# A gated cross-attention block on one core: the opening of batch 0 reordered

## The chip, the cores and the metric

The kernel runs on one core of a Trainium2 chip. A core has five engines that run their own instruction streams and meet only at semaphores: TensorE (PE in the profile; its weight loads are PEld), VectorE (DVE), ScalarE (ACT), GpSimd (POOL) and SyncE (SP), which here only issues DMA transfers. Any of SyncE, ScalarE and GpSimd can issue transfers; so far SyncE issues all of them. The metric is the device time of one execution in microseconds, the median over runs.

## The reference, cut to what matters

```python
# x (4, 512, 256), context (4, 1601, 256), mask (512, 1601) int32, all else float32
q = layernorm(x) @ Wq + bq                       # one head of width 256
k = context @ Wk + bk
v = context @ Wv + bv
s = where(mask == 0, -1e9, (q @ k.T) / 4)        # the same mask for the four batches
x = x + tanh(g_x) * ((softmax(s) @ v) @ Wo + bo)
h = gelu(layernorm(x) @ ternary(W1).T + b1)      # 1024 wide
x = x + tanh(g_f) * (h @ ternary(W2).T + b2)
# ternary(w): round(w / mean|w|) clipped to -1, 0, 1
```

## The kernel before, in words

The four batches run one after the other. The weights are folded first: M = Wq Wk^T / 4 and Wvo = Wv Wo, so that the queries are multiplied by M and the scores are taken straight against the context; the attention output is context-wide and is multiplied by Wvo. What the biases add to a score per query row (the row terms r) is a product of the normed x with a vector U, made by DVE. Products that need accuracy are done in three parts from a high and a low half of each operand (`_hi`, `_lo`). For everything that passes through a PSUM bank `e_ps`, PE fills the bank, ScalarE writes the high half (`high`, line 742) and DVE subtracts to get the low half (`low`, lines 887 and 892) and frees the bank (`e_free`). There are four such banks (`EB`), used in turn, and two for scores (`SB`).

The order of the opening is written out by hand in `PRO` (line 72). WqT and WkT are transposed weights (line 476), M is their product (line 580), UC holds U and the bias constants (line 591; it waits for `rep_ready`, which DVE's `replicate` of bk gives), X0 and X1 are the transposed normed x, Q0 and Q1 the queries (line 481), C0 to C7 the transposed context, S1 the mean of |W1|, WvT and Wvo the value weights, bvo the output bias. PE, ScalarE and DVE each walk through the same list in program order. `PRO_SCORES` (line 75) says behind which entries the scores 0 to 7 (two row tiles of four column chunks) are made: PE (line 481), ScalarE adds r (line 758), DVE adds the mask bias and takes the row maximum (line 942). A score waits until the score two before it has been taken by DVE.

DVE's part of the opening, beyond low halves: the layer norm of x behind WkT (lines 953 to 991) with `replicate(0, bkc)` inside it, the four `row_terms` and `publish_r` behind C1 (lines 1000 and 1009; ScalarE waits for `r_ready` ahead of score 0, and SyncE waits for it ahead of the next x), four conversions of the int32 mask into a bf16 bias (`mask_to_bias`, line 1033), and the first two comparisons of the ternary rounding (lines 1050 and 1055). ScalarE's part, beyond high halves: the sum of |W1| behind score 1 (line 780), the first exponentials behind score 4 (line 766).

GpSimd sets constants and the identity, waits for the context of batch 0, casts it to its high half in four pieces (line 459), subtracts for the low half (`split_context`, line 426), and then does the last two steps of the ternary rounding for each of four weight halves (`ternarise`, lines 433 and 435), each of which waits for DVE's comparison. `c_split` counts the low halves: PE's products with the context wait for it piece by piece from the first attention product on, and SyncE waits for the fourth before it loads the next batch's context into the same buffer `raw` (line 332). SyncE's queue goes on from there to W2 (line 392).

SyncE issues the opening's loads in this order: Wq, Wk, x, bk, bq, the context (two transfers), mask 0 and 1, the gates, bv, Wv, Wo, bo and b2, b1, mask 2, W1, mask 3. After the opening, batch 0 goes on with scores 8 to 15, then the attention products, then the feed-forward part. Batches 1 to 3 use the same code, without the ternary work.

## Time and profile before

| what | before |
|---|---|
| median of the runs | 334.97 us (334.91, 334.97, 338.26) |
| profiled execution: span from its first to its last instruction | 333.3 us, 1.7 less than the median; its own device time is not among the results |
| PE busy | 297.8 us (89%) |
| DVE busy | 263.5 us (79%) |
| ScalarE busy | 176.1 us (53%) |
| GpSimd busy | 81.9 us (25%) |
| share of the chain that ended last | PE 54%, DVE 27%, issue 12%, ACT 5%, DMA 1% |
| moved by DMA | 19.84 MB, mean 60 GB/s |

The busy shares are means over the whole program. The chain of waits is followed back from the last instruction: at each step to what released it. "Issue" is time in which an engine waited for nothing that the profile shows. The change touches the first 60 us or so, and there the shares differ from these.

### The profile page before, as it was taken

The numbers are of one execution on the slowest core, as the hardware profiler recorded it, in microseconds if no ns is written. First come the engines' busy times: TensorE is split into PE (matmuls) and PEld (weight loads), VectorE is DVE, ScalarE is ACT, GpSimd is POOL, SyncE is SP. The second block draws the span as 40 slices with busy tenths as digits, with TensorE's granted clock in tenths as the row PEclk, the third lists the DMA queues.
The fourth block names the chain that finished last, engine by engine and source line by source line (L and its number), as shares of the span: only waits on it lengthen the run. The fifth ranks groups of instructions, "written<-read, shape, count | busy, mean of one in ns | idle before, by whom it ended". The sixth has DMA issues, their size and how long they took to land.

```text
span 333.3 us, 6301 instructions
## 1 busy us (share of the span) xinstructions
PE 297.8 (89%) x2126; PEld 283.1 (85%) x2126; DVE 263.5 (79%) x786; ACT 176.1 (53%) x345; POOL 81.9 (25%) x70
## 2 busy tenths in 40 slices
PE   3947879989699979999999889999999889999785
PEld 3736769889599979999999789999999789999775
DVE  3799799999997997897577986877769977635775
ACT  1324663744126957774438675854349577811522
POOL 1480053205351381210010750300011913001020
PEclk9986997999999999999999999999999999999999
DMA  7996050030000001810000004600000003000000
GB/s 194 354 283 234 2 176 24 3 123 2 0 2 0 2 32 45 280 33 2 2 2 0 1 33 134 221 0 0 0 0 0 32 0 94 3 2 1 0 33 31
DMA packets 18351, 19.84 MB, mean 60 GB/s; under 512 B 2708, under 2 KB 17560, under 8 KB 18328
## 3 DMA queue, kind: packets, MB, share of 16 engines
q1 hardware_dynamic: 18328, 19.55, 18.6%
q8 instruction: 13, 0.21, 0.3%
q14 instruction: 10, 0.08, 0.1%
HBM read 17.45 MB, written 2.10 MB: 59 GB/s over the span
## 4 chain that ended last, share of the span: by engine, by line
PE 54%; DVE 27%; issue 12%; ACT 5%; DMA 1%; DVEq 0%; SPq 0%; ACTq 0%
PE acc L649 18%; PE s_ps L481 12%; PE e_ps L476 10%; PE e_ps L481 6%; PE acc L675 6%; DVE pt_lo L1123 5%; DVE pt_hi L1121 4%; DVE pt_lo L892 3%; ACT hid L799 1%; DVE tmp L1055 1%; DVE junk L1000 1%; PE e_ps L580 1%; ACT probs L766 1%; DVE xT_lo L892 1%; PE e_ps L591 1%
## 5 line engine op out<-in xcount | busy, mean ns | idle before, releaser
L758 ACT ACTIVATE s_ps<-s_ps,r_now 128x402 f32<-128x402 f32 (+1 forms) x64 | 36.3, 569 | 49.4 <-PE s_ps L481 43.9
L649 PE MATMUL acc<-pt_hi,c_hi 128*128 128x256 f32 (+1 forms) x208 | 62.3, 300 | 0.0
L649 PE MATMUL acc<-pt_hi,c_lo 128*128 128x256 f32 (+1 forms) x208 | 58.7, 282 | 0.0
L649 PE MATMUL acc<-pt_lo,c_hi 128*128 128x256 f32 (+1 forms) x208 | 58.7, 282 | 0.0
L481 PE MATMUL s_ps<-cT_hi,qT_hi 128*128 128x400 f32 (+1 forms) x128 | 48.9, 382 | 7.5 <-DVE cmax L942 4.9
L942 DVE CUSTOM_DVE_ANT_0 probs<-s_ps,mbias 128x402 f32<-128x402 f32 (+1 forms) x64 | 36.5, 570 | 13.2 <-issue 13.0
L452 POOL TENSOR_TENSOR xr<-xr,tb 128x256 f32<-128x256 f32 x16 | 13.7, 876 | 132.5 <-DVE xn L991 132.5
L481 PE MATMUL s_ps<-cT_hi,qT_lo 128*128 128x400 f32 (+1 forms) x128 | 45.2, 353 | 0.0
L481 PE MATMUL s_ps<-cT_lo,qT_hi 128*128 128x400 f32 (+1 forms) x128 | 45.0, 352 | 0.0
L892 DVE TENSOR_TENSOR pt_lo<-e_ps,pt_hi 128x512 fp32r<-128x512 f32 (+1 forms) x64 | 36.6, 585 | 9.6 <-ACT pt_hi L742 8.1
L742 ACT ACTIVATE pt_hi<-e_ps 128x512 fp32r<-128x512 f32 (+1 forms) x64 | 31.5, 509 | 17.5 <-PE e_ps L476 17.5
L675 PE MATMUL acc<-w2T,pt_hi 128*128 128x256 f32 x128 | 33.6, 298 | 7.8 <-DVE pt_lo L1123 7.7
L649 PEld LDWEIGHTS acc<-pt_lo,c_hi 128*128 128x128 f32 (+1 forms) x208 | 39.7, 191 | 0.1
L649 PEld LDWEIGHTS acc<-pt_hi,c_hi 128*128 128x128 f32 (+1 forms) x208 | 39.6, 190 | 0.1
L649 PEld LDWEIGHTS acc<-pt_hi,c_lo 128*128 128x128 f32 (+1 forms) x208 | 39.5, 190 | 0.0
L426 POOL TENSOR_TENSOR c_lo<-raw,c_hi 128x1024 fp32r<-128x1024 f32 (+1 forms) x16 | 33.6, 2124 | 2.8 <-ACT c_hi L774 2.8
L799 ACT ACTIVATE hid<-e_ps,b1c 128x256 f32<-128x256 f32 x64 | 26.5, 475 | 14.8 <-PE e_ps L481 13.1
L675 PEld LDWEIGHTS acc<-w2T,pt_hi 128*128 128x128 f32 x128 | 24.1, 188 | 11.4 <-DVE pt_lo L1123 10.7
L481 PEld LDWEIGHTS s_ps<-cT_hi,qT_hi 128*128 128x128 f32 x128 | 25.0, 196 | 10.0 <-DVE cmax L942 6.9
L766 ACT ACTIVATE probs<-probs,nmax 128x1024 f32<-128x1024 f32 (+1 forms) x32 | 30.7, 960 | 3.5 <-DVE nmax L948 3.5
L481 PE MATMUL e_ps<-xT_hi,w1T 128*128 128x256 f32 x128 | 31.6, 285 | 0.8 <-DVE xT_lo L892 0.8
L476 PE MATMUL e_ps<-ident,probs 128*128 128x128 f32 (+1 forms) x208 | 31.9, 273 | 0.0
(129 smaller groups left out, 681.9 us busy)
## 6 DMA issues: line engine op xcount, KB each, us to landing
raw<-in_ctx_dram SPq DMA_DIRECT2D x4, 1536.0 KB
mask_i<-in_mask_SxS_ik_dram SPq DMA_DIRECT2D x4, 800.5 KB, 8.6
xl<-in_x_dram SPq DMA_DIRECT2D x4, 512.0 KB, 4.7
xr<-in_x_dram SPq DMA_DIRECT2D x4, 512.0 KB, 6.3
out_dram<-xr SPq DMA_DIRECT2D x8, 256.0 KB, 2.1
w1raw<-in_L_ffn_W_dram SPq DMA_DIRECT2D x1, 1024.0 KB, 8.4
w2raw<-in_L_ffn_W_dram SPq DMA_DIRECT2D x1, 1024.0 KB, 4.8
raw<-in_ctx_dram SPq DMA_DIRECT2D x4, 65.0 KB
```

What stands on the lines that cost most here:

```text
L426: nc.gpsimd.tensor_tensor(c_lo[0:n, k, :], raw[0:n, k, :], f32(c_hi[0:n, k, :]), ALU.subtract).then_inc(c_split, 1)
L476: return nc.tensor.transpose(out_, in_, ident[0:n, 0:n])
L481: ins = nc.tensor.matmul(ps, l, r, start=start and i == 0, stop=stop and i == len(parts) - 1)
L649: ins = nc.tensor.matmul(acc[h][:, d * D:(d + 1) * D], l, r, start=k == 0 and d == 0 and i == 0, stop=k == KT - 1 and d == DC - 1 and i == ...
L675: ins = nc.tensor.matmul(acc[h][:, (t % 2) * D:(t % 2 + 1) * D], part[:, f, q], w2T[:, f, :], start=f == 0 and t % 2 == 0 and j == 0, stop ...
L742: nc.scalar.activation(pick(dst), psum_view(bank, rows, width, parts), ACT.Identity, bias=bias, scale=scale).then_inc(e_hi, 1)
L758: nc.scalar.activation(s_ps[c % SB][:, 0:w], s_ps[c % SB][:, 0:w], ACT.Identity, bias=r_now[:, t:t + 1]).then_inc(s_biased, 1)
L766: nc.scalar.activation(v, v, ACT.Exp, bias=nmax[:, t:t + 1], accum_out=sums[:, t, h:h + 1]).then_inc(exp_done, 1)
L799: ins = nc.scalar.activation(hid[:, i % 4, j * D:(j + 1) * D], e_ps[at.bank(name)][:, j * D:(j + 1) * D], ACT.Gelu, bias=b1c[:, f:f + 1])
L892: ins = nc.vector.tensor_tensor(pick(dlo), ps, hi, ALU.subtract)
L942: nc.vector.tensor_tensor_reduce(probs[:, t % 2, k], s_ps[c % SB][:, 0:w], mbias[:, t, k], 1.0, MASKED, ALU.add, ALU.max, cmax[:, t % 2, c ...
L1123: nc.vector.tensor_tensor(pt_lo[dst], src, f32(pt_hi[dst]), ALU.subtract).then_inc(e_free, 1)
```

## The change

SyncE keeps Wq and Wk and then loads the small vectors, the masks and the rest; x and the two parts of the context are issued by ScalarE as its first instructions. ScalarE copies WqT and WkT out of PSUM, which DVE did. GpSimd converts the masks: 0 and 1 ahead of the context's casts, 2 and 3 behind them. Its subtractions for the low half of batch 0's context move into the ternary work: two behind the first weight half, two behind the second. PE runs nine products of the identity with ones into a bank that is not used yet. In `PRO`, Q1 comes ahead of C2; the row terms come behind Q1 instead of C1; scores 0 and 1 come behind C3 and C5 instead of C5 and C7; the replication of bk comes behind the layer norm.

```diff
--- before.py
+++ after.py
@@ -69,10 +69,12 @@
 
 
 
-PRO = ["WqT", "WkT", "M", "UC", "X0", "X1", "C0", "C1", "Q0", "C2", "Q1", "C3", "C4", "C5", "C6",
+PRO = ["WqT", "WkT", "M", "UC", "X0", "X1", "C0", "C1", "Q0", "Q1", "C2", "C3", "C4", "C5", "C6",
        "C7", "S1", "WvT", "Wvo", "bvo"]
 
-PRO_SCORES = {"C5": [0], "C7": [1, 2, 3, 4], "S1": [5], "WvT": [6, 7]}
+PRO_SCORES = {"C3": [0], "C5": [1], "C7": [2, 3, 4], "S1": [5], "WvT": [6, 7]}
+
+WARM = 9
 
 
 SCORE = {n: [f"T{n - AHEAD}"] for n in range(AHEAD, NS)}
@@ -322,18 +324,17 @@
 
         block = stack.enter_context(nc.Block())
 
+        def load_x(queue, dst, b, done):
+            queue.dma_start(dst[:], of(xv, b, "b p t d -> (b p) t d")).then_inc(done, 16)
+
+        def load_context(queue, b):
+            queue.dma_start(raw[:, 0:KT - 1, :],
+                            of(cfull, b, "b p t d -> (b p) t d")).then_inc(raw_loaded, 16)
+            queue.dma_start(raw[0:KREM, KT - 1, :],
+                            of(crem, b, "b p d -> (b p) d")).then_inc(raw_loaded, 16)
 
         @block.sync
         def _(sp):
-            def load_x(dst, b, done):
-                sp.dma_start(dst[:], of(xv, b, "b p t d -> (b p) t d")).then_inc(done, 16)
-
-            def load_context(b):
-                sp.dma_start(raw[:, 0:KT - 1, :],
-                             of(cfull, b, "b p t d -> (b p) t d")).then_inc(raw_loaded, 16)
-                sp.dma_start(raw[0:KREM, KT - 1, :],
-                             of(crem, b, "b p d -> (b p) d")).then_inc(raw_loaded, 16)
-
             def load_weight(i, w, done):
                 sp.dma_start(wraw[:, i, :, :], w.rearrange("(c p) n -> p c n", p=P)
                              ).then_inc(done, 16)
@@ -345,18 +346,16 @@
 
             load_weight(0, Wq, qk_loaded)
             load_weight(1, Wk, qk_loaded)
-            load_x(xl, 0, xl_loaded)
             load_column(bkc, bk, qk_bias_loaded)
             load_column(bqc, bq, qk_bias_loaded)
-            load_context(0)
+            for i, g in enumerate((g_x, g_f)):
+                sp.dma_start(graw[:, i:i + 1], g.partition_broadcast(P)
+                             ).then_inc(bias_loaded, 16)
+            load_column(bvc, bv, bias_loaded)
             for t in range(TT):
                 sp.dma_start(mask_i[:, t, :], mask[t * P:(t + 1) * P, :]
                              ).then_inc(mask_loaded[t], 16)
                 if t == 1:
-                    for i, g in enumerate((g_x, g_f)):
-                        sp.dma_start(graw[:, i:i + 1], g.partition_broadcast(P)
-                                     ).then_inc(bias_loaded, 16)
-                    load_column(bvc, bv, bias_loaded)
                     load_weight(2, Wv, vo_loaded)
                     load_weight(3, Wo, vo_loaded)
                     for dst, src in ((tb1, bo), (tb2, b2)):
@@ -375,17 +374,17 @@
                         sp.wait_ge(r_ready, 1)
                     else:
                         sp.wait_ge(e_full, at.base(len(MID), len(FIRST), len(PRO)))
-                    load_x(xl, b + 1, xl_loaded)
+                    load_x(sp, xl, b + 1, xl_loaded)
                 if not at.first:
 
                     sp.wait_ge(out_stored, b * (16 * 2))
-                load_x(xr, b, xr_loaded)
+                load_x(sp, xr, b, xr_loaded)
                 if not at.last:
 
                     sp.wait_ge(c_split, 4 * b + 4)
                     if at.first:
                         sp.wait_ge(e_full, len(PRO))
-                    load_context(b + 1)
+                    load_context(sp, b + 1)
                 if at.first:
 
                     sp.wait_ge(e_full, at.use("A3") + 1)
@@ -418,9 +417,14 @@
                                     channel_multiplier=1).then_inc(const_ready, 1)
             pool.wait_ge(const_ready, 5)
 
-            def split_context(b):
-
-                for piece in range(4):
+            def mask_to_bias(t):
+                pool.wait_ge(mask_loaded[t], 16)
+                nc.gpsimd.tensor_scalar(mbias[:, t, :], mask_i[:, t, :], 0, MASKED, ALU.is_equal,
+                                        ALU.mult).then_inc(mask_ready, 1)
+
+            def split_context(b, pieces=range(4)):
+
+                for piece in pieces:
                     k, n = key_tiles(piece)
                     pool.wait_ge(c_hi_ready, 4 * b + (piece + 1))
                     nc.gpsimd.tensor_tensor(c_lo[0:n, k, :], raw[0:n, k, :], f32(c_hi[0:n, k, :]),
@@ -436,10 +440,16 @@
 
             def batch(b):
                 at = Batch(b)
-                split_context(b)
                 if at.first:
-                    for half in range(4):
-                        ternarise(half)
+
+                    ternarise(0)
+                    split_context(b, range(2))
+                    ternarise(1)
+                    split_context(b, range(2, 4))
+                    ternarise(2)
+                    ternarise(3)
+                else:
+                    split_context(b)
 
                 pool.wait_ge(e_free, PRO.index("bvo") + 1)
                 pool.wait_ge(xr_loaded, 16 * b + 16)
@@ -453,10 +463,14 @@
                     ins.then_inc(x1b_ready, 1)
 
 
+            mask_to_bias(0)
+            mask_to_bias(1)
             pool.wait_ge(raw_loaded, 32)
             for piece in range(4):
                 k, n = key_tiles(piece)
                 nc.gpsimd.tensor_copy(c_hi[0:n, k, :], raw[0:n, k, :]).then_inc(c_hi_ready, 1)
+            mask_to_bias(2)
+            mask_to_bias(3)
             batch(0)
             with pool.Fori(1, BATCH - 1) as b:
                 batch(b)
@@ -618,6 +632,9 @@
             def prologue():
 
                 pe.wait_ge(const_ready, 5)
+
+                for _ in range(WARM):
+                    nc.tensor.matmul(acc[0][:, 0:P], ident[:], ones[:], start=True, stop=True)
                 for i, name in enumerate(PRO):
                     exchange(i, name, i % EB, 0)
                     for n in PRO_SCORES.get(name, []):
@@ -841,7 +858,15 @@
                 elif name[0] != "F":
                     one(at, name)
 
+            load_x(act, xl, 0, xl_loaded)
+            load_context(act, 0)
             for i, name in enumerate(PRO):
+                if name in ("WqT", "WkT"):
+
+                    act.wait_ge(e_full, i + 1)
+                    nc.scalar.activation(wT[:, i, :, :],
+                                         e_ps[i % EB][:].rearrange("p (e r) -> p e r", e=DC),
+                                         ACT.Identity).then_inc(e_free, 1)
                 if name == "Q0":
 
                     act.wait_ge(e_free, PRO.index("UC") + 1)
@@ -897,10 +922,9 @@
                 kind, i = name[0], int(name[1:]) if name[1:].isdigit() else 0
                 dve.wait_ge(e_full, count + 1)
                 ps = e_ps[bank]
-                if name in ("WqT", "WkT", "WvT"):
-                    w = ("WqT", "WkT", "WvT").index(name)
+                if name == "WvT":
                     ins = nc.vector.tensor_copy(
-                        wT[:, w, :, :], ps[:].rearrange("p (e r) -> p e r", e=DC))
+                        wT[:, 2, :, :], ps[:].rearrange("p (e r) -> p e r", e=DC))
                 elif name == "UC":
                     nc.vector.tensor_copy(U[:], ps[:, 0:D])
                     ins = nc.vector.tensor_scalar(uc[:], ps[:, D:D + 3], SCALE, None, ALU.mult)
@@ -1028,11 +1052,6 @@
                         scalar=gain[:, t:t + 1], in1=xr[:, t, :], op0=ALU.mult, op1=ALU.add)
                 ins.then_inc(e_free, 1)
 
-            def mask_to_bias(t):
-                dve.wait_ge(mask_loaded[t], 16)
-                nc.vector.tensor_scalar(mbias[:, t, :], mask_i[:, t, :], 0, MASKED, ALU.is_equal,
-                                        ALU.mult).then_inc(mask_ready, 1)
-
             def sum_of_w2(half):
                 dve.wait_ge(w2_loaded, 16)
                 nc.vector.tensor_reduce(wsum[:, half:half + 1], w2raw[:, half, :], AX.X, ALU.add,
@@ -1067,33 +1086,27 @@
             for i, name in enumerate(PRO):
                 if by_act(name):
                     low(i, pro_hi(name), name, i % EB, 0)
-                else:
+                elif name not in ("WqT", "WkT"):
                     take(i, name, i % EB)
                 if name == "WkT":
                     dve.wait_ge(xl_loaded, 16)
                     ln_stats(xl)
-                    dve.wait_ge(qk_bias_loaded, 32)
-                    dve.wait_ge(const_ready, 5)
-                    replicate(0, bkc)
                     ln_seed()
                     ln_round(0)
                     ln_round(1)
                     ln_apply(xl, xl, xn_ready)
-                if name == "C1":
+                    dve.wait_ge(qk_bias_loaded, 32)
+                    dve.wait_ge(const_ready, 5)
+                    replicate(0, bkc)
+                if name == "Q1":
                     dve.wait_ge(e_free, PRO.index("UC") + 1)
                     row_terms(0)
                     publish_r()
-                if name == "Q1":
-                    mask_to_bias(0)
                 for n in PRO_SCORES.get(name, []):
 
                     if n % NCH == 0:
                         dve.wait_ge(mask_ready, n // NCH + 1)
                     mask_scores(0, n)
-                    if n == 0:
-                        mask_to_bias(1)
-                    if n in (3, 4):
-                        mask_to_bias(n - 1)
                     if n == 6:
                         ternary_above(0)
                     if n == 7:
```

## Rows read from the trace of the kernel before

**Rows 1.** windows of the whole span: stage, length, busy time by engine, clock, DMA share, GB/s
```profile
0.00:25.70 25.70, 14.58 (x68) 12.07 (x68) 18.10 (x48) 6.29 (x10) 12.01 (x18) 0.95 0.92 282
...
25.70:44.90 19.20, 16.66 (x82) 14.84 (x83) 16.25 (x50) 11.10 (x21) 0.52 (x1) 0.89 0.26 86
...
44.90:62.00 17.10, 13.98 (x79) 13.12 (x79) 16.32 (x39) 9.86 (x23) 9.01 (x4) 0.90 0.31 97
```

**Rows 2.** timeline, PE: start us, duration us, instruction, count [idle before <- releaser]
```profile
4.50 1.94 PE L476 MATMUL e_ps<-ident,wraw 128*128 128x128 f32 x8 [4.50 <-DMA wraw<-in_L_xattn_Wk_dram]
...
7.22 3.78 PE L580 MATMUL e_ps<-wT 128*128 128x256 f32 x8 [0.78 <-DVE wT L902]
...
10.80 1.91 PE L591 MATMUL e_ps<-wT,rep 128*128 128x256 f32 x4
...
13.12 1.03 PE L591 MATMUL e_ps<-bqc,wT 128*128 128x1 f32 x8
...
41.51 1.89 PE L580 MATMUL e_ps<-wraw,wT 128*128 128x256 f32 x8
```

**Rows 3.** timeline, DVE: the layer norm's first and last rows
```profile
7.16 1.41 DVE L953 BATCH_NORM_STATS2 stats<-xl 128x6 f32<-128x256 f32 x4
...
11.54 1.38 DVE L991 TENSOR_SCALAR xl<-xl,mv,rs 128x256 f32<-128x256 f32 x4
```

**Rows 4.** timeline of 12 to 28 us, and the summary of line 1000
```profile
12.89 3.35 POOL L459 CAST c_hi<-raw 128x1024 fp32r<-128x1024 f32 x4 [11.38 <-DMA raw<-in_ctx_dram]
...
16.21 7.75 POOL L426 TENSOR_TENSOR c_lo<-raw,c_hi 128x1024 fp32r<-128x1024 f32 x4
...
L1000 DVE CUSTOM_DVE_ANT_0 junk<-xl,U,uc x16: 475/481/6510, 17.7 to 227.9; 128x256 bf16<-128x256 f32 x16
...
20.25 0.69 ACT L742 ACTIVATE qT_hi<-e_ps,uc 128x512 fp32r<-128x512 f32 x1 [0.59 <-PE e_ps L481]
...
26.51 1.97 PE L476 MATMUL e_ps<-ident,raw 128*128 128x128 f32 x8 [5.86 <-DVE qT_lo L887]
```

**Rows 5.** timeline of 45 to 52 us, DVE and GpSimd
```profile
45.26 1.66 DVE L911 TENSOR_SCALAR tb<-tb,tg 128x256 f32<-128x256 f32 x1
...
46.84 2.50 DVE L912 TENSOR_SCALAR tb<-tb,tg 128x256 f32<-128x256 f32 x1
...
46.85 2.35 POOL L435 TENSOR_TENSOR w1raw<-w1raw,tmp 128x1024 f32<-128x1024 f32 x1
...
51.48 0.74 DVE L1050 TENSOR_SCALAR tmp<-w1raw,thr 128x1024 f32<-128x1024 f32 x1
```

**Rows 6.** timeline, SyncE's queue, and a window of 7.2 to 11 us
```profile
3.83 3.25 SPq L334 DMA_DIRECT2D raw<-in_ctx_dram  x1
...
7.20:11.00 3.80, 3.78 (x9) 3.07 (x10) 3.48 (x21) 0.00 (x0) 0.00 (x0) 1.00 1.06 360
```

**Rows 7.** summary of line 1033, landings of the mask, timeline of ScalarE
```profile
L1033 DVE TENSOR_SCALAR mbias<-mask_i x4: 986/987/995, 27.6 to 37.9; 128x1601 bf16<-128x1601 int32 x4
...
DMA to landing us min/median/max: 7.5/8.6/9.8
...
32.17 1.90 ACT L780 ACTIVATE w1abs<-w1raw 128x2048 f32<-128x2048 f32 x1
```

**Rows 8.** timeline of 101 to 116 us, GpSimd and DVE
```profile
101.44 1.43 POOL L452 TENSOR_TENSOR xr<-xr,tb 128x256 f32<-128x256 f32 x2 [5.00 <-DVE xn L991]
...
114.10 1.99 POOL L452 TENSOR_TENSOR xr<-xr,tb 128x256 f32<-128x256 f32 x2 [11.23 <-DVE xn L991]
...
114.39 1.11 DVE L1123 TENSOR_TENSOR pt_lo<-hid,pt_hi 128x512 fp32r<-128x512 f32 x1
```

**Rows 9.** timeline of 57 to 72 us, GpSimd, SyncE's queue and DVE
```profile
57.81 2.40 POOL L435 TENSOR_TENSOR w1raw<-w1raw,tmp 128x1024 f32<-128x1024 f32 x1
...
65.57 0.37 SPq L392 DMA_DIRECT2D w2raw<-in_L_ffn_W_dram  x1
...
71.45 1.20 DVE L1038 TENSOR_REDUCE wsum<-w2raw 128x1 f32<-128x1024 f32 x1
```

## The prediction

> **What bounds the kernel now.** I read the stage windows first: they say who is busy where. Up to 25.7 us, which is the copy that publishes the first row terms, PE is busy 14.58 us and DVE 18.10; from there to the end of the low half of Wvo (44.9) the two are close, 16.66 and 16.25 of 19.20; from 44.9 to 62 DVE is busy 16.32 of 17.10 [rows 1]. So batch 0 runs on DVE, and a microsecond that DVE loses there is lost to the program. From 98 us on the two kernels are the same code.
>
> Then the timeline of the opening. PE starts when Wk lands and takes 3.78 us for the eight matmuls of M, where the same kind of eight take 1.89 at 41.5: the opening runs at the lower of the clock's two levels (1.2 GHz) [rows 2]. The layer norm on DVE starts when x has landed, 7.16, and ends at 12.92, the two replications of bk inside it [rows 3].
>
> The largest hole comes next. GpSimd casts the context from 12.89 and subtracts from 16.21 to 23.96 without a gap. DVE's first row-term instruction starts at 17.7 and takes 6.51 us where the median of its kind is 0.48; it ends within 0.3 us after GpSimd. PE then waits 5.86 us for a low half of Q that DVE could not reach [rows 4]. An instruction of DVE with two SBUF inputs waits there for GpSimd. The same is seen at 45.26 and 46.84, where two small scalings of 128x256 take 1.66 and 2.50 us beside the ternary subtractions [rows 5].
>
> **The change, part by part.** The sum is made against the profiled execution (span 333.3 us); the median of the runs is 334.97, 1.7 above it, and I carry differences over unchanged.
>
> *Loads from two queues.* x was third in SyncE's queue and is now first in ScalarE's; so it can be issued about 1.0 us sooner (two issues of half a microsecond stood ahead). But the DMA engines' busy share is 1.06 at 360 GB/s between 7.2 and 11 us [rows 6]: bytes, not issues, set the landing. Wq, Wk and x are 1 MB whichever goes first. I take x at 6.3 us. Bounds: 5.3 (nothing in its way) and 7.4 (ScalarE's table load stands ahead of its issues, or SyncE's small loads, now ahead of the masks, take turns). The remainder load of the context held its issuing queue for 3.25 us [rows 6]; on ScalarE that would hold up the copy of WqT. It is covered: M would still end before the replication that UC waits for, and if the cover went it is at most 1 us. By the Trainium skill (DMA: Bandwidth & Descriptors, "Issuing engines are not separate DMA queues") a second issuing engine saves only issue time, as all transfers interleave on the same 16 engines. By it alone x would gain the 1.0 us of issue and the context would lose what the masks take.
>
> *Replication behind the norm.* From x landed to both done stays 5.76 us [rows 3], but UC, which could start at 10.80 [rows 2], now waits for 6.3 + 5.76 = 12.1. UC and its small products took from 10.80 to 14.15, the large ones at the slow rate; I take 2.6 (0.9 less for those at the full one is the end below, 3.35 the end above), so UC ends at 14.7 and not at 14.15: 0.5 us lost.
>
> *Weight copies on ScalarE, idle matmuls.* With Wk in at 5.0 (its landing starts PE at 4.50 now, and x shares the engines), the eight transposes, the 0.8 us to M's start and M end at 5.0 + 1.0 + 0.8 + 1.9 = 8.7 at the full clock, or 5.0 + 1.9 + 0.8 + 3.8 = 11.5 at the lower level [rows 2], both before 12.1. So neither the 0.1 us of the copies nor M's 1.89 us is on the path: the covering work is the norm. The nine idle matmuls cost at most nine times half of 0.47 us, 2.1 us from 1.6 on, before Wk has landed: nothing. They can give back up to 0.7 us in UC, in the bounds.
>
> *Context products and the split behind the ternary work.* Row terms now come after both Q. The high half of Q1 ends at 20.94 [rows 4]; without C2 in front (four transposes, a quarter of the eight's 1.97 at the lower rate: 0.5), with UC 0.5 late, and a low half of about 0.7 behind it, row terms start at 21.7 instead of 17.7. They take 8.0 - 6.03 = 1.95 us without the stall. Publication: 23.6 instead of 25.7, **gain 2.1 us**. Of the 6.03 us stall two thirds go to that waiting for Q1.
>
> *Masks on GpSimd.* DVE loses 4 x 0.987 = 3.95 us of conversion, all between 25.7 and 44.9 [rows 7]. Not all is gained. ScalarE's sum over W1 (1.90 [rows 7]) now stands directly behind score 1, ahead of the high halves of C6 and C7, and its two exponentials still stand ahead of score 5. Laid out score by score, two conversions stood on DVE ahead of a score that was ready, the other two were half hidden by ScalarE. I take **1.6 us**, bounds 0.5 and 3.95. On GpSimd a conversion costs 1.6 us by the rate of its cast (3.35 for 3.25 tiles of 1024 columns [rows 4]) to 3.8 by the rate of its subtraction; I take the near end, 2. The first masks landed 7.5 us or more behind their issue [rows 7], so mask 0 comes at 13 to 15, when DVE reads PSUM, which the trace shows unhindered. Mask 2 may land upon the row terms: **0.4 lost**, bounds 0 and 2.
>
> *The splits' new place.* Splits 0 and 1 now follow the second ternary subtraction with nothing between. Where GpSimd ran two additions back to back while DVE subtracted, DVE's row is 1.11 us and GpSimd's pair took 1.99 instead of 1.43: DVE came in between them [rows 8]. If it does so here, tb2's scaling ends at 49.3 as before, split 0 runs to 51.7, the ternary comparison at 51.48 waits 0.3 and the one after score 10 another 0.4: **0.7 lost**. Splits 2 and 3 (1.25 of the 3.25 tiles that took 7.75: 3.0 us) follow the second ternary step and end at 63.2, where DVE is at work on PSUM and the statistics: nothing.
>
> *Context 1 and W2.* The context buffer is now free at 63.2 (57.81 + 2.40 + 3.0) and not with the end of the opening, 18 us earlier, so its 1.6 MB go in front of W2, issued at 65.57. At 360 GB/s the 2.6 MB are in at about 71.8; DVE's sum over W2 starts at 71.45 [rows 9]. **0.5 lost**, bounds 0 and 2.
>
> Sum: -2.1 - 1.6 + 0.4 + 0.7 + 0.5 = -2.1, so 334.97 - 2.1 = **332.9 us**.
>
> **The rivals.**
>
> *Faster by over 1%.* x lands at 5.3, UC runs at the full clock, and all four conversions were on DVE's path: -2.1 - 1.0 - 0.7 - 3.95 + 0.7 + 0.5 = -6.55. The case runs from there to -3.3; its middle is -5.0, 330.0 us. For it: DVE is 0.85 busy between 25.7 and 44.9 [rows 1]. Against it: ScalarE's sum and exponentials, which do not shrink.
>
> *Slower: the port is not given up between back-to-back instructions.* The row of 6.51 us spans the ends of three subtractions and DVE did not get in once [rows 4]. If that is how it goes, tb2's scaling waits for both splits, 4.8 us instead of 0.7, and the casts, which now follow two mask conversions, or mask 2, hold the row terms for a further 2.4. Result: -2.1 + 4.1 + 2.4 = +4.4, 339.4 us. It turns the sign once DVE is held for 2.1 us more than in the forecast. Against it stand [rows 8], which recur in each batch. The Trainium skill (SBUF — State Buffer, "Who interferes with whom") says that whoever issues first gets the shared pair for the whole instruction and the other fully blocks; a hold of one instruction is the forecast, and the 6.51 us is more than that.
>
> *The first row term isn't slow for GpSimd.* It is the first of its kind in the program, and might pay for that. Then the stall only moves: -2.1 + 6.0 = +3.9, 338.9 us. Against it: it ends just after GpSimd does [rows 4], and a scaling that isn't the first of its kind is held in the same way [rows 5].
>
> **How the numbers follow.** Forecast (a gain too small to tell) 0.42, faster case 0.35, port kept 0.17, first use 0.06. About 1%, 3.3 us, is what a measurement tells from no change. The forecast's own spread, the bounds of its terms partly compensating, is 331.6 to 337. The range takes in most of the faster case and of the slower: 328.5 to 339.5, with some 0.1 left out on each side.
>
> **What would show it.** Right: row terms of 0.5 us each at about 22, publication at 23 to 24.5 us, no DVE conversion, the end of Wvo's low half at 41 to 42. The 1.6 fails if score 7 follows publication by more or less than some 15.5 us. tb2's scaling at 2.5 us and no more shows that DVE gets between; at 5 or above the rival. The last term is wrong if DVE's sum over W2 follows its predecessor without a wait. If x lands before 5.5 or UC ends before 14, the opening was priced too dear. A mask conversion inside the layer norm or the row terms, or a PE at half rate through Q0 and Q1, would make the forecast wrong from the start.

## The result and the profile after

The changed kernel takes **348.03 us**, median of 4 runs (346.92 to 350.5). The kernel before, run beside it on the same chip, takes 335.05. The ratio is 1.038, 95% interval 1.034 to 1.042: slower by 13 us. I had forecast 332.9, no change within what can be told, with a range of 328.5 to 339.5: the prediction is wrong. Ratios are of the fast executions alone: one that takes over 1.5% more than the fastest of its kernel is left out of them, as were two of the four of u_loads and one of the five of u_warm.

The profiled execution of after spans 348.7 us, against 333.3 before: 15.4 us more. It is the slowest of the four (350.50), 2.5 us above their median, so its losses add up to more than the 13 us. The copy that publishes the row terms, the low half of Wvo, the first sum over W2 and GpSimd's first addition in each batch mark the way:

| mark | before | after | difference |
|---|---|---|---|
| row terms published | 25.7 | 30.9 | +5.2 |
| low half of Wvo ends | 44.9 | 50.1 | +5.2 |
| sum over W2 starts | 71.45 | 80.13 | +8.7 |
| batch 0, 1, 2: tb1 added to xr | 93.65, 139.77, 210.79 | 102.70, 149.48, 218.98 | +9.0, +9.7, +8.2 |
| batch 3: the same | 279.90 | 295.40 | +15.5 |
| span | 333.3 | 348.7 | +15.4 |

So there are three losses: 5.2 us in the opening, 3.5 between Wvo and W2, and 7.3 between the marks of batches 2 and 3, in code that neither the diff nor the prediction touched.

The first two vary from trace to trace. In pad_dve, pad_front, front1, front2 and front16, which are the changed kernel with 1 to 16 tiny DVE instructions more, the row terms are published at 28.5 to 29.6 and the sum over W2 starts at 75.1 to 77.1: 2.8 to 3.9 and 3.6 to 5.7 us later than before.

The windows of after come first: stretch, length, busy time of PE, PE's weight loads, DVE, ScalarE and GpSimd, granted clock, DMA share, GB/s.

```profile
0.00:14.50 14.50, 11.15 (x58) 9.77 (x58) 6.52 (x30) 3.42 (x5) 0.94 (x10) 1.00 0.81 262
14.50:18.80 4.30, 0.07 (x2) 0.06 (x1) 1.29 (x2) 0.73 (x2) 2.71 (x1) 0.87 1.12 310
18.80:30.90 12.10, 9.64 (x42) 8.06 (x42) 6.87 (x17) 3.55 (x6) 12.10 (x6) 0.76 0.59 222
30.90:50.10 19.20, 16.33 (x68) 14.92 (x69) 11.23 (x43) 10.86 (x21) 12.01 (x4) 0.73 0.17 56
50.10:67.00 16.90, 13.15 (x72) 11.48 (x70) 16.83 (x35) 8.98 (x20) 13.82 (x7) 0.90 0.01 1
```

Between 14.5 and 18.8 PE does nothing (0.07 us), and from there to 50.1 its granted clock is 0.76 and 0.73 on average. It is not low throughout: 0.50 from 18 to 22, 1.00 from 26 to 30, 0.50 again from 34 to 38, and 1.00 from 42 on. The stage from publication to Wvo is 19.2 us long in both kernels, though DVE is busy in it for 11.23 us instead of 16.25 [rows 1].

The timeline of after, 5 to 31 us: start, duration, instruction, count, idle time before it and what ended it.

```profile
5.43 1.41 DVE L977 BATCH_NORM_STATS2 stats<-xl 128x6 f32<-128x256 f32 x4 [5.43 <-DMA xl<-in_x_dram]
8.59 1.99 PE L594 MATMUL e_ps<-wT 128*128 128x256 f32 x8 [0.69 <-ACT wT L867]
11.25 1.13 PE L605 MATMUL e_ps<-wT,rep 128*128 128x256 f32 x4 [0.67 <-DVE rep L1081]
16.09 11.23 POOL L422 TENSOR_SCALAR mbias<-mask_i 128x1601 bf16<-128x1601 int32 x2 [14.58 <-DMA mask_i<-in_mask_SxS_ik_dram]
18.77 1.09 PE L490 MATMUL e_ps<-ident,raw 128*128 128x128 f32 x4 [4.23 <-DMA raw<-in_ctx_dram]
26.75 0.48 DVE L1024 CUSTOM_DVE_ANT_0 junk<-xl,U,uc 128x256 bf16<-128x256 f32 x1
27.28 3.97 POOL L471 CAST c_hi<-raw 128x1024 fp32r<-128x1024 f32 x4
28.75 1.24 DVE L1024 CUSTOM_DVE_ANT_0 junk<-xl,U,uc 128x256 bf16<-128x256 f32 x1
30.05 0.87 DVE L1033 COPY r_now<-r_next 128x4 f32<-128x4 f32 x1
31.21 11.21 POOL L422 TENSOR_SCALAR mbias<-mask_i 128x1601 bf16<-128x1601 int32 x2
```

Up to UC this is better than forecast: x at 5.43, M at the full clock, UC from 11.25. Then PE has 4.23 us with nothing to do until the context lands at 18.77, where GpSimd's cast of it could start at 12.89 before [rows 4]. And a mask conversion on GpSimd lasts 5.6 us, where DVE took 0.987 [rows 7].

Of the chain of waits of after, the three pieces of PE's score products (start, duration):

```profile
32.16 2.37 PE s_ps L495 x6
34.74 2.10 PE s_ps L495 x6
37.66 4.24 PE s_ps L495 x12
```

Before, two of the four mask conversions stood in the chain here. Now the score products do, 8.7 us of them, six in 2.1 us or more where six took 1.91 and 1.38 in the chain of before.

The timeline from 52 to 83 us:

```profile
52.08 2.51 DVE L936 TENSOR_SCALAR tb<-tb,tg 128x256 f32<-128x256 f32 x1
54.40 4.79 POOL L430 TENSOR_TENSOR c_lo<-raw,c_hi 128x1024 fp32r<-128x1024 f32 x2
56.72 3.01 DVE L1069 TENSOR_SCALAR tmp<-w1raw,thr 128x1024 f32<-128x1024 f32 x1
72.28 0.38 SPq L391 DMA_DIRECT2D w2raw<-in_L_ffn_W_dram  x1
80.13 2.35 DVE L1057 TENSOR_REDUCE wsum<-w2raw 128x1 f32<-128x1024 f32 x2 [1.86 <-DMA w2raw<-in_L_ffn_W_dram]
82.62 0.98 PE L616 MATMUL e_ps<-wsum,ones 128*128 128x1 f32 x4 [3.06 <-DVE wsum L1057]
```

The ternary comparison takes 3.01 us instead of 0.74 [rows 5] and ends half a microsecond after the second split does; DVE then waits 1.86 us for W2, and PE 3.06 for the sum over it.

Last, the turn of DVE's loop between batches 1 and 2, on the timeline:

```profile
210.29 0.88 DVE L1144 SCALAR_TENSOR_TENSOR xr<-acc,tg,xr 128x256 f32<-128x256 f32 x2 [1.38 <-PE acc L692]
217.02 0.69 DVE L917 TENSOR_TENSOR pt_lo<-e_ps,pt_hi 128x512 fp32r<-128x512 f32 x1 [5.86 <-issue]
```

The windows of the same stretch:

```profile
211.00:219.00 8.00, 3.43 (x20) 3.10 (x20) 2.14 (x8) 2.42 (x5) 0.02 (x1) 0.79 0.70 214
219.00:226.00 7.00, 7.00 (x35) 6.71 (x35) 4.58 (x19) 3.05 (x7) 2.77 (x4) 0.75 0.53 180
```

And of the page's DMA queues the one that carries instructions (packets, MB, share of 16 engines):

```profile
q14 instruction: 15, 0.12, 0.1%
```

DVE does nothing for 5.86 us, and the profile shows nothing that it waits for. PE runs dry behind it, and then has the clock 0.75 for 7 us.

### The profile page after: what moved, and what is told of

It reads as the page before. It is cut to its first block, busy times and chain, and to the rows that moved or that the text cites. A ratio compares the mean times of both kernels' runs of the same rounds, so it can differ in the third digit from the quotient of the medians.

```text
span 348.7 us, 6336 instructions
## 1 busy us (share of the span) xinstructions
PE 308.9 (89%) x2144; PEld 293.8 (84%) x2144; DVE 255.5 (73%) x780; ACT 177.5 (51%) x347; POOL 104.8 (30%) x74
## 4 chain that ended last, share of the span: by engine, by line
PE 56%; DVE 20%; issue 10%; DMA 7%; ACT 5%; ACTq 0%; DVEq 0%
PE acc L666 19%; PE s_ps L495 14%; PE e_ps L490 10%; PE e_ps L495 7%; PE acc L692 6%; DVE pt_lo L1136 5%; DMA raw<-in_ctx_dram 5%; DVE pt_hi L1134 4%; DMA w2raw<-in_L_ffn_W_dram 2%; ACT hid L816 1%; DVE tmp L1069 1%; ACT probs L783 1%; DVE tmp L1074 1%; DVE pt_lo L917 1%; ACT L816 1%
## 5 line engine op out<-in xcount | busy, mean ns | idle before, releaser
L495 PE MATMUL s_ps<-cT_hi,qT_hi 128*128 128x400 f32 (+1 forms) x128 | 50.9, 398 | 14.4 <-DVE cmax L966 9.5
L666 PE MATMUL acc<-pt_hi,c_hi 128*128 128x256 f32 (+1 forms) x208 | 63.3, 304 | 0.0
L666 PE MATMUL acc<-pt_hi,c_lo 128*128 128x256 f32 (+1 forms) x208 | 59.5, 286 | 0.0
L666 PE MATMUL acc<-pt_lo,c_hi 128*128 128x256 f32 (+1 forms) x208 | 59.5, 286 | 0.0
L917 DVE TENSOR_TENSOR pt_lo<-e_ps,pt_hi 128x512 fp32r<-128x512 f32 (+1 forms) x64 | 36.6, 584 | 15.4 <-ACT pt_hi L759 8.2
L495 PE MATMUL s_ps<-cT_hi,qT_lo 128*128 128x400 f32 (+1 forms) x128 | 47.0, 367 | 0.0
L495 PE MATMUL s_ps<-cT_lo,qT_hi 128*128 128x400 f32 (+1 forms) x128 | 46.6, 364 | 0.0
L495 PEld LDWEIGHTS s_ps<-cT_hi,qT_hi 128*128 128x128 f32 x128 | 26.2, 205 | 17.7 <-DVE cmax L966 11.1
L666 PEld LDWEIGHTS acc<-pt_lo,c_hi 128*128 128x128 f32 (+1 forms) x208 | 40.5, 195 | 0.1
L666 PEld LDWEIGHTS acc<-pt_hi,c_hi 128*128 128x128 f32 (+1 forms) x208 | 40.4, 194 | 0.1
L666 PEld LDWEIGHTS acc<-pt_hi,c_lo 128*128 128x128 f32 (+1 forms) x208 | 40.3, 194 | 0.0
```

Of the source, the lines that this page charges most:

```text
L495: ins = nc.tensor.matmul(ps, l, r, start=start and i == 0, stop=stop and i == len(parts) - 1)
L666: ins = nc.tensor.matmul(acc[h][:, d * D:(d + 1) * D], l, r, start=k == 0 and d == 0 and i == 0, stop=k == KT - 1 and d == DC - 1 and i == ...
L917: ins = nc.vector.tensor_tensor(pick(dlo), ps, hi, ALU.subtract)
```

## The experiments

The runs stand in four groups by suspect, with the idle matmuls last. The kernel before was run beside each; its medians were 335.1 to 336.9, so kernels are compared by their ratio to it.

### The masks

**u_masks**: the changed kernel with the conversions back on DVE.

```diff
-            mask_to_bias(0)          # GpSimd, ahead of the casts; 2 and 3 behind them
-            mask_to_bias(1)
+                if name == "Q1": ... publish_r(); mask_to_bias(0)      # DVE
+                    if n == 0: mask_to_bias(1)
+                    if n in (3, 4): mask_to_bias(n - 1)
```

> The changed kernel with one part undone: the four mask conversions are back on DVE, mask 0 behind publish_r, mask 1 behind score 0, masks 2 and 3 behind scores 3 and 4. Theory L (loads: the context lands at 18.7 us instead of 12.9 because it shares the DMA engines with the masks, PE starves and turns cold): the landing is untouched, GpSimd's conversions of 5.6 us cost only the 2.4 us that the casts at 27.3 to 31.2 hold the row terms, and DVE gets 4 us of work back, half hidden: 346 to 349 us. Theory M (masks: 5.6 us conversions on GpSimd are what costs most): 339 to 342 us.

Measured: 338.15 us, ratio 1.006 (1.003 to 1.009). More than three quarters of the loss is gone, and the time lies below the range of either theory. Its timeline:

```profile
17.52 3.35 POOL L464 CAST c_hi<-raw 128x1024 fp32r<-128x1024 f32 x4 [16.00 <-DMA raw<-in_ctx_dram]
27.33 0.16 DVE L1024 COPY r_now<-r_next 128x4 f32<-128x4 f32 x1
```

The context is still late (17.52), publication is 3.4 us sooner than in the changed kernel, and DVE's idle time at the loop turn isn't there. So this one edit undoes two things at once, which the later runs take apart.

**b_masks**: the kernel before with only the conversions moved to GpSimd, two ahead of the casts and two behind.

> The kernel before with one part of the change: the four mask conversions on GpSimd, 0 and 1 ahead of the casts, 2 and 3 behind them. The conversions of 5.6 us stand in front of casts and of the subtractions of the context. Theory M: row terms at 17.7 wait for conversions and casts (to about 26 or later), publication at 30 or later instead of 25.7, plus the loop's 7 us by theory P as DVE has four instructions fewer: 345 to 350 us. If the loop's idle time is a matter of the new order and not of the four instructions: 338 to 342 us.

Measured: 343.09 us, ratio 1.019 (1.015 to 1.023): the move alone costs 6 us, a time in neither of the expected ranges. Its timeline:

```profile
15.38 11.23 POOL L423 TENSOR_SCALAR mbias<-mask_i 128x1601 bf16<-128x1601 int32 x2 [13.88 <-DMA mask_i<-in_mask_SxS_ik_dram]
17.49 2.31 DVE L1009 CUSTOM_DVE_ANT_0 junk<-xl,U,uc 128x256 bf16<-128x256 f32 x1
21.19 5.45 DVE L1018 COPY r_now<-r_next 128x4 f32<-128x4 f32 x1
...
40.98 8.07 DVE L1066 TENSOR_SCALAR rep<-ones,bvc 128x128 f32<-128x128 f32 x2
41.09 7.67 POOL L431 TENSOR_TENSOR c_lo<-raw,c_hi 128x1024 fp32r<-128x1024 f32 x4
```

A copy of 128x4 lasts 5.45 us and ends with the second conversion. Further on, the first of two replications, 0.24 us each otherwise, lasts 7.88 and ends just behind the four subtractions: DVE wasn't let in between any two of them. The loop turn has no idle time.

**forms**: the changed kernel with its four conversions in four forms. Three of the four row tiles get a wrong mask by it, so only the durations are read (one run, 348.50 us).

```diff
+                if t == 0: tensor_scalar(mbias, mask_i, 0, MASKED, is_equal, mult)
+                elif t == 1: tensor_scalar(mbias, mask_i, 0, None, is_equal)
+                elif t == 2: tensor_copy(mbias, mask_i)
+                else: tensor_scalar(mbias, mask_i.bitcast(F32), 0.0, MASKED, is_equal, mult)
```

> The changed kernel with its four mask conversions on GpSimd in four forms, output 128x1601 bf16 in all: mask 0 as it is (int32 in, is_equal and mult), mask 1 with is_equal alone, mask 2 a plain copy from int32, mask 3 with the input read as fp32 and both operations; so the mask that the scores get is wrong for three of the four tiles. Theory A (the int32 input is what makes 5.6 us): masks 0, 1 and 2 take about 5.6 us and mask 3 about 1.6 to 3 us. Theory B (the two operations are, each a pass of its own): 5.6, about 3, about 3, 5.6. Theory C (the 16-bit output is): all four 5.6. The time is only looked at: 345 to 351.

```profile
16.34 5.64 POOL L423 TENSOR_SCALAR mbias<-mask_i 128x1601 bf16<-128x1601 int32 x1 [14.84 <-DMA mask_i<-in_mask_SxS_ik_dram]
21.95 4.26 POOL L426 TENSOR_SCALAR mbias<-mask_i 128x1601 bf16<-128x1601 int32 x1
29.78 1.52 POOL L429 CAST mbias<-mask_i 128x1601 bf16<-128x1601 int32 x1
31.27 5.62 POOL L431 TENSOR_SCALAR mbias<-mask_i 128x1601 bf16<-128x1601 f32 x1
```

None of the three theories: a plain copy from int32 to bf16 runs at the rate of the cast (1.52 us), the comparison alone costs 4.26, the multiplication 1.4 more, and the input's type nothing. It is the arithmetic of this instruction that is slow on GpSimd, not the conversion. Other operations than these two were not tried.

### The loads

**u_loads**: the changed kernel with x, context, columns and gates back in their old order, all on SyncE's queue. **u_masks_loads**: the same and the conversions back on DVE.

```diff
-            load_x(act, xl, 0, xl_loaded)
-            load_context(act, 0)
...
             load_weight(1, Wk, qk_loaded)
+            load_x(sp, xl, 0, xl_loaded)
             load_column(bkc, ...); load_column(bqc, ...)
+            load_context(sp, 0)
```

> The changed kernel with one part undone: x and the context are issued by SyncE again, in the old order, ahead of the masks. Theory L: the context lands at about 13 us again, Q starts some 4 us sooner and at the full clock, 341 to 343 us. Theory M: the conversions of masks 0 and 1, 5.6 us each, now run from about 15 to 26 us, across the row terms at 21 to 22, which need the port: publication stays at 27 or later and the time stays at 345 to 348 us.

Measured: 349.06 us, ratio 1.026 (1.017 to 1.035). The four executions lie between 343.38 and 353.92, and the interval touches that of the changed kernel (1.034 to 1.042), so what the order of the loads is worth with the masks on GpSimd stays open. The trace is of the execution of 351.64. In it PE comes to the context at 18.61, no sooner than in the changed kernel, having waited 3.53 us for the replication, and the copy for publication lasts 5.82 us beside a conversion.

> The changed kernel with two parts undone: masks on DVE and the old order of loads on one queue. What is left is the order in PRO, the weight copies on ScalarE, the replication behind the norm, the idle matmuls and the split's new place. If loads and masks together are the loss, the opening is as fast as before or faster (publication at 23 to 24 us against 25.8), and only the split's place costs: 2.3 us in the ternary comparison and about 3 us at the sum over W2: 334 to 338 us. If the new order itself costs, 339 us or more.

Measured: 340.60 us, ratio 1.014 (1.008 to 1.020), slower than with the new loads (1.006), and in the range expected if the new order itself costs. Here the context is early (cast from 12.52), but the replication, now behind the norm, is late:

```profile
7.17 1.41 DVE L968 BATCH_NORM_STATS2 stats<-xl 128x6 f32<-128x256 f32 x4 [7.17 <-DMA xl<-in_x_dram]
13.76 2.07 PE L598 MATMUL e_ps<-wT,rep 128*128 128x256 f32 x4 [4.62 <-DVE rep L1077]
18.22 0.42 DVE L920 COPY U<-e_ps 128x256 f32<-128x256 f32 x1 [3.92 <-PE e_ps L598]
```

M ends at 9.1, PE waits 4.62 us for the replication, and UC then takes the time of the lower clock. The replication's new place is right only with x early.

**ctx_first** therefore keeps x on ScalarE's queue, puts the context back on SyncE's, ahead of the masks, and has the conversions on DVE.

```diff
             load_x(act, xl, 0, xl_loaded)
-            load_context(act, 0)
...
             load_column(bqc, bq, qk_bias_loaded)
+            load_context(sp, 0)
```

> The changed kernel with the mask conversion back on DVE (as in the run that undid the masks alone, 338.15 us) and with the context loaded by SP's queue ahead of Wv, Wo, W1 and the masks; x stays on ACT's queue. Theory A (the context came late, 17.5 instead of 12.9, because it shared the queues with the masks, and through it C0, the Q products at the lower clock and the publication): the context lands by 13.5, the Q products of the opening take 0.40 us each again, r_now is published at 23 to 24 instead of 27.3, and the time is 333.5 to 336. Theory B (the new order of products, row terms behind Q1, is what made the publication late): r_now at 26.5 or later, 337 to 339.

Measured: 335.68 us, ratio 0.997 (0.993 to 1.000); against u_masks (1.006) about 3 us less. Theory A holds. Its timeline:

```profile
12.50 3.35 POOL L465 CAST c_hi<-raw 128x1024 fp32r<-128x1024 f32 x4 [10.99 <-DMA raw<-in_ctx_dram]
21.64 0.48 DVE L1015 CUSTOM_DVE_ANT_0 junk<-xl,U,uc 128x256 bf16<-128x256 f32 x1
23.52 0.17 DVE L1024 COPY r_now<-r_next 128x4 f32<-128x4 f32 x1
```

This is the opening that the prediction described: row terms from 21.7, publication at 23.6. It comes about only without the masks in the context's way.

### The splits

**b_split**: the kernel before with only the splits moved behind the ternary steps.

```diff
-                split_context(b)
                 if at.first:
-                    for half in range(4): ternarise(half)
+                    ternarise(0); split_context(b, range(2))
+                    ternarise(1); split_context(b, range(2, 4))
+                    ternarise(2); ternarise(3)
```

> The kernel before with one part of the change: the subtractions of the context moved into the ternary work, two pieces behind the first weight half, two behind the second. The prediction's step: the first row term takes 0.5 us instead of 6.5, publication some 6 us sooner (19.7 us), of which the score stage gives back part, then 2.3 us lost in the ternary comparison and up to 3 us at the sum over W2: 330 to 333 us. If the first row term is slow because it is the first of its kind, publication stays at 25.7 and the time is 338 to 341 us.

Measured: **332.66 us, ratio 0.987 (0.984 to 0.991)**. It has the lowest time and ratio of all runs, and is faster than both kernels of the comparison.

```profile
16.75 0.48 DVE L1005 CUSTOM_DVE_ANT_0 junk<-xl,U,uc 128x256 bf16<-128x256 f32 x1
18.62 0.17 DVE L1014 COPY r_now<-r_next 128x4 f32<-128x4 f32 x1
...
43.22 4.81 POOL L426 TENSOR_TENSOR c_lo<-raw,c_hi 128x1024 fp32r<-128x1024 f32 x2
45.54 3.04 DVE L1055 TENSOR_SCALAR tmp<-w1raw,thr 128x1024 f32<-128x1024 f32 x1
```

The stall of 6.51 us [rows 4] is gone, not moved: the first row term takes 0.48. Publication is 6.9 us earlier, the end of Wvo's low half 6.0 (38.9), the sum over W2 2.9 (68.59): 3.1 us are given back on the way, with the comparison again held by a pair of splits and a wait of 1.48 us for W2.

**u_split**: the changed kernel with the splits back in front of the ternary work.

> The changed kernel with one part undone: GpSimd subtracts all four pieces of the context ahead of the ternary work. The subtractions then run behind mask 3, from 42.4 to 50 us. Theory S (the split's place costs 2.3 us in the ternary comparison, and by the late release of the context buffer 1.9 us of DVE's wait for W2): the sum over W2 starts without a wait, but the subtractions hold the comparisons at 46.9 and 48.3, some 3 us: 345 to 347 us. If the place of the split is the main loss, 341 us or less; if it is nothing, 348 us.

Measured: 349.32 us, ratio 1.038 (1.032 to 1.044), no difference. The splits then hold bvc's replications for 7.56 us and Wvo ends 5.6 us later; the sum over W2 starts at 80.2 all the same. In the changed kernel GpSimd reaches the splits only at 42, since the masks stand in front: the old place no longer hits the row terms, so leaving it no longer gains anything.

**new1** is an attempt at a better kernel from the one before: nine idle matmuls, x issued by ScalarE, splits behind publication but ahead of the ternary work, mask 0 converted ahead of publication and mask 1 behind score 2.

> The kernel before with nine idle matmuls first, x issued by ScalarE as its first instruction (the context stays in SyncE's queue ahead of the masks), GpSimd's subtractions of the context behind publish_r, mask 0 converted ahead of publish_r and mask 1 behind score 2. No instruction leaves DVE's stream. If x on its own queue and the port are what the change had right, publication comes at 17.5 to 19 us, the subtractions hold at most one conversion, and nothing is released later than before: 328 to 331 us. If the conversions are held by the subtractions: 332 to 334 us.

Measured: 333.45 us, ratio 0.990 (0.985 to 0.995): faster than before by 1%, but no better than b_split. Its norm's last four instructions took 2.84 us instead of 1.38, beside the cast, PE waited 3.34 us for them, and the row terms were published at 24.2, where I expected 17.5 to 19.

**split_w2**: b_split, and W2's load ahead of batch 1's context on SyncE's queue.

```diff
+                        sp.wait_ge(e_full, at.use("A3") + 1)
+                        sp.dma_start(w2raw[:], ...)
                     load_context(b + 1)
```

> The kernel before with the splits behind the first ternary work (332.66 us alone) and with W2 loaded ahead of batch 1's context on SP's queue, each still behind its own waits. Theory A (the sum over W2 comes late because W2 shares the bandwidth with the context ahead of it): W2's sum comes at 65 to 67 instead of 68.6, PE's wait of 2.7 for it goes, and the time is 329.5 to 331.5. Theory B (the sum is not on the path, since the next batch's context then comes late): 332 to 334.

Measured: 334.56 us, ratio 0.994 (0.990 to 0.997), slower than b_split. The sum over W2 did start 1.5 us sooner (67.11), but batch 1's context was issued at 61.7 instead of 58.9, and PE had a transpose of it ahead of the sum's product: it waited 3.9 us, and the product came at 72.85 instead of 71.08. This is theory B, though the time lies 0.6 us above its range.

### The loop turn

**pad_dve**: the changed kernel with four memsets of 128x1 on DVE where the conversions stood, each behind its wait for the mask, in a gate buffer four columns wider.

```diff
+            def padding(t):
+                dve.wait_ge(mask_loaded[t], 16)
+                nc.vector.memset(gate[:, NS + 6 + t:NS + 7 + t], 0.0)
```

> The changed kernel, masks still on GpSimd, with four 128x1 memsets added to DVE where its four mask conversions stood (each behind the same wait for the mask), so that DVE's stream ahead of its loop over batches 1 and 2 has as many instructions as before. In the three runs whose masks are on GpSimd DVE stands idle 5.9 to 6.1 us at the turn of its loop, waiting for nothing; in the three with masks on DVE it doesn't. Theory P (the length of the stream ahead of the loop decides on that idle time): it is gone here and the time falls by the 6 us and the matmuls at half rate behind it, 7 us in all: 340 to 342 us. Theory Q (the idle time follows from GpSimd's conversions themselves or from the later opening): 347 to 349 us.

Measured: 342.19 us, ratio 1.016 (1.012 to 1.020): by the ratios 7 us less than the changed kernel, for four instructions more. The masks still take 5.6 us each on GpSimd; the loop turn has no idle time.

**pad_front**: the four memsets at the very start of DVE's stream, without waits. **front1**, **front2**, **front16**: one, two and sixteen of them.

```diff
+            for t in range(4):
+                nc.vector.memset(gate[:, NS + 6 + t:NS + 7 + t], 0.0)
             for i, name in enumerate(PRO):
```

> The changed kernel with four memsets of 128x1 at the very start of DVE's stream, where DVE has nothing to do, and nothing else. Theory P (DVE's idle time of 5.9 us at its loop turn hangs on where the stream's code lies ahead of the loop, and on nothing that happens in the opening): the idle time is gone, the opening and the publication (30.9) stay as they were, and the time is 341.5 to 343.5. Theory Q (the four memsets of the earlier run helped by what they waited for, in the opening and score stage, and the idle time follows from the schedule): the idle time stays at 5 to 6 us and the time at 347 to 349.

Measured: 340.24 us, ratio 1.011 (1.004 to 1.017). Theory P holds for the idle time. The time is 1.3 us below its range, and publication came at 29.6, not 30.9. Its loop turn on the timeline:

```profile
208.51 0.87 DVE L1146 SCALAR_TENSOR_TENSOR xr<-acc,tg,xr 128x256 f32<-128x256 f32 x2 [1.38 <-PE acc L692]
209.50 0.69 DVE L917 TENSOR_TENSOR pt_lo<-e_ps,pt_hi 128x512 fp32r<-128x512 f32 x1
```

And its instruction queue:

```profile
q14 instruction: 10, 0.08, 0.1%
```

> The changed kernel with one 128x1 memset at the very start of DVE's stream instead of four. Theory R (the idle time at DVE's loop turn hangs on an exact placement, and any shift of the stream takes it away): no idle time over 1 us before DVE's first instruction of the turned loop at about 213, time 339 to 343. Theory S (a stream that is shorter than some length has it, whatever the exact place): still 5 to 6 us, time 346 to 349.

> The same with two memsets, DVE's stream then as long as that of the kernel before with its masks on GpSimd (782 executed instructions), which had no idle time. Theories R and S both: no idle time, time 339 to 343. If the idle time stays, neither count nor length of the stream decides it, but what is in it.

> The same with sixteen memsets. Theory R: it may be there or not, as the placement repeats or not; theory S: no idle time, time 339 to 343.

Measured, one run each: 340.68, 338.46 and 340.39 us, none with the idle time: theory R, one instruction of shift is enough. Over all traces the two marks go together: the five kernels whose DVE stream is as long as that of the changed kernel (it, u_split, u_loads, forms, u_warm) have an idle time of 5.9 to 6.1 us and 15 or 16 packets in that queue; the others and the kernel before have no such idle time and 10 packets.

The trace of front1 also shows the stage behind publication with the clock at 1.00 throughout. Of its chain of waits, the same three pieces of the score products:

```profile
29.75 1.35 PE s_ps L495 x6
31.50 1.32 PE s_ps L495 x6
34.23 2.46 PE s_ps L495 x12
```

And on its timeline, beside the last mask conversion:

```profile
40.18 1.95 DVE L1081 TENSOR_SCALAR rep<-ones,bvc 128x128 f32<-128x128 f32 x2
```

The products stand for 5.1 us instead of 8.7, but the replications take 1.95 instead of 0.48, and the stage from publication to Wvo is 17.9 us long instead of 19.2.

### The idle matmuls

**u_warm**: the changed kernel with WARM = 0.

> The changed kernel without its nine idle matmuls. Theory A (they give M the full clock, and that is all): M takes 3.7 to 3.9 instead of 1.99, UC comes up to 1.5 later, C0 still waits for the context until 18.7, and the time is that of the changed kernel, 347 to 349. Theory B (with PE idle from 14.5 to 18.8 anyway, they don't matter, but their absence shifts PE's or DVE's timing at the loop turn): 341 to 345.

Measured: 348.85 us, ratio 1.036 (1.031 to 1.041), no difference.

```profile
8.96 3.78 PE L594 MATMUL e_ps<-wT 128*128 128x256 f32 x8 [0.69 <-ACT wT L867]
19.23 1.94 PE L490 MATMUL e_ps<-ident,raw 128*128 128x128 f32 x8 [2.34 <-DMA raw<-in_ctx_dram]
```

M takes twice as long and UC starts 1.3 us later (12.53), but PE waits for the context all the same, 2.34 us instead of 4.23, and comes to it only 0.5 us later (19.23). Most of what they gain is lost to the next wait. This trace is of the execution of 354.00; further on it has the copy for publication at 5.82 us, as u_loads has.

## Why the prediction was wrong

**"Loads from two queues": the failing step in the opening.** I gave x a time (6.3; it was 5.43, near the bound of 5.3) and the context none. The consequence stood in one sentence beside the sum, drawn from the Trainium skill (DMA: Bandwidth & Descriptors, "Issuing engines are not separate DMA queues"): all transfers interleave on the same 16 engines, whichever engine issued them. The traces agree: behind x the context landed at 12.9 while it stood ahead of the masks, at 18.8 and 17.5 beside them, and at 12.5 once it stood ahead again. It had stood ahead of the four masks of 0.8 MB each and now shared the engines with them, on a path where [rows 6] already showed every DMA engine busy. Measured: some 3 us, ctx_first against u_masks.

**What PE does while it waits.** The list of what would show me wrong had "PE at half rate through Q0, Q1", and so it was: the idle time of 4.23 us was followed by Q products of 0.63 us instead of 0.40, nine of the twelve, most of them at a clock of 0.50. In ctx_first, where PE had no such wait, and in forms, where it was 1.33 us, they took 0.40. The sum had no term for it. The low half of Q1 came at 26.1, where I had row terms at 21.7.

**"Replication behind the norm"** was priced too dear for the new loads (UC from 11.25, not 12.1), and its danger not at all: with x at 7.2 it costs a PE wait of 4.62 us.

**"Weight copies on ScalarE, idle matmuls"**: taken as 0 us. For the idle matmuls the runs agree (1.036 without them, 1.038 with), within the half per cent of the intervals; the copies were not run alone. M at the full clock took 1.99, at the lower level 3.78.

**"Context products and the split behind the ternary work"**: the mechanism was right and undersized. I had said that row terms are held by GpSimd and that moving the splits frees them. Alone, that move gives 6.9 us at publication and 2.5 in the span, because nothing then forces the row terms behind Q1. It also ends the rival by which the first row term is slow as the first of its kind: it takes 0.48 there. The gain of 2.1 at 23.6 that I summed appeared to the tenth in ctx_first, in part by luck: UC started at 11.38 there, not at 12.1, and the transposes behind it ran at the lower clock (0.64 from 14 to 18). In the changed kernel publication came at 30.9.

**"Masks on GpSimd": mis-sized, and with the wrong sign.** The price of a conversion was taken as 2 us within 1.6 to 3.8; it is 5.6. The bounds came from a cast and a subtraction, and neither was a comparison with a multiplication: the plain copy did take 1.52, the near end. So 22.4 us of GpSimd stand where I had 8; the casts come behind two of them, at 27.28, upon the last two row terms (1.13 and 1.24 instead of 0.48) and the copy (0.87). How much such a meeting costs differs from trace to trace: in the changed kernel the copy ended 0.3 us before the third conversion began, in u_loads and u_warm it started 0.2 us before it and took 5.82. The gain of 1.6 on DVE did not come whole in any trace in which the copy was not held so. In the changed kernel the stage from publication to Wvo stayed 19.2 us long, with PE's products, at the lower clock, in the conversions' place in the chain. But the clock is not all of it: front1 and front2, at 1.00, are at 17.9, pad_front at 0.91 is at 19.4, and u_masks, with the conversions on DVE, at 18.0. So at most 1.3 us of the 1.6 were gained there. Alone, the move costs 6 us (b_masks).

**"The splits' new place": 0.7 became 2.3.** tb2's scaling took 2.51 and no more, as forecast, but the comparison waited 2.3 us, for the whole second split. In b_split the stage from Wvo to the sum over W2 became 3.1 us longer by this and by the wait for W2 together. The rival "the port is not given up" named tb2's scaling as the victim; the right victim was the next DVE instruction of that kind. The rule I cited there (Trainium skill, SBUF — State Buffer, "Who interferes with whom") says, of DVE's instructions in a two-port mode, that whoever issues first holds the shared pair for its whole instruction. The rows of b_masks show more than one instruction's hold: 7.88 us over four subtractions.

**"Context 1 and W2": 0.5 became 1.9 on DVE**, and PE's wait for the sum went from 1.08 to 3.06. The mechanism was the one forecast, the next context in front of W2; the size was not, and the late schedule is not the reason, as b_split with its early one still waits 1.48. This is part of the 3.5 us between the marks, not beside them.

**Not in the prediction: the loop turn.** "From 98 us on the two kernels are the same code" was true of the instructions, not of where they lie. Six DVE instructions fewer ahead of the loop cost 5.9 us of DVE and some of PE's clock behind it, 7.3 between the marks of batches 2 and 3. That it hangs on the length of the stream ahead of the loop, and so on the place of the code, is shown by pad_front and front1. That it is a fetch of instructions is an inference from the extra packets. It agrees with the Trainium skill (Runtime: NRT & Kernel Launch, "Instruction fetch mechanics"), by which a branch to code outside the pages held has to wait for a DMA of them. Why it is this length has not been tried.

**The sum by the runs**, as ratios to before. Changed kernel 1.038; without the loop turn's idle time 1.011 to 1.016; with the masks on DVE too 1.006; with the context early too 0.997. From there b_split at 0.987 is some 3 us away, with publication at 23.7 and not 18.8. The row terms behind Q1 are the likely cause, as Q1's low half ends some 2 us behind publication in b_split; no run has moved them alone. The rest of what each step costs depends on the others, as u_split (nothing) and b_split (4 us) show.

## What to carry to other kernels

When a load is moved to another queue, write down for every load that it passes, or is passed by, the bytes that now share the engines with it, and give a landing time to each, not only to the one it was done for. Price an instruction that moves to GpSimd by a row with the same operation, as a cast says nothing of a comparison; then look at which back-to-back GpSimd instructions the next SBUF-to-SBUF work on DVE meets. And before a loss far from an edit is explained by its schedule, shift the engine's stream by one harmless instruction and look whether it stays. Such runs give further traces of the same schedule as well, and tell how far a mark of one trace can be trusted.

## What the runs showed of the hardware

- GpSimd, 128x1601 to bf16: copy from int32 1.52 us, is_equal 4.26, is_equal and mult 5.62 to 5.64 whether the input is int32 or fp32. DVE did the last in 0.99.
- DVE's SBUF-to-SBUF instructions beside GpSimd: shut out over four back-to-back subtractions (8.07 in b_masks and 7.56 us in u_split for a pair that takes 0.48 alone), and for one more split where it came at the seam of two (3.01 instead of 0.74). Beside casts it got in after each one (1.13 and 1.24 instead of 0.48). During a mask conversion of 5.6 us the kind of DVE instruction made a difference. Copies of 128x4 and replications were held to its end (5.45 in b_masks, 5.82 in u_loads, 1.95 in front1). Row terms, which read two tiles in SBUF, were held only until 1.2 us before it (2.31 in b_masks, 1.57 in pad_dve, 0.73 in front16), and those behind them ran in 0.48. Why stays open.
- An idle time of 5.9 us at DVE's loop turn, with 5 or 6 more packets in an instruction queue, came with one length of the stream and went with 1, 2, 4 or 16 instructions more.
